# A K chunk of 128 features with the last 16 on row groups, and one pivot step per first-loop step

**Profiler page.** The page is one execution under the profiler, slowest core; times in us unless marked ns, Lnnn a source line. Parts: engine busy times, 40 slices in busy tenths (PEclk is TensorE's granted clock), DMA queues, the critical chain, the costliest instruction groups (busy, mean ns, idle before and its releaser), DMA issues.

```text
span 482.0 us, 12214 instructions
## 1 busy us (share of the span) xinstructions
PE 368.5 (76%) x5185; PEld 255.9 (53%) x5185; DVE 276.7 (57%) x887; ACT 120.4 (25%) x222; POOL 127.6 (26%) x236
## 2 busy tenths in 40 slices
PE   2675779774958888885899756875999388886896
PEld 1643444663947787774338324553467243555346
DVE  5836661639899967568614679866211725466501
ACT  1010110100300112122120157841213026663130
POOL 9501112213324431231604173013011213053103
PEclk9987775555786678788899895999999686999899
DMA  8900006749000000000000200000000000000001
GB/s 186 211 7 0 0 1 158 152 101 201 5 4 3 3 5 4 3 3 3 0 0 20 79 0 2 1 3 2 1 0 1 0 1 0 1 3 1 0 0 50
DMA packets 12981, 14.66 MB, mean 30 GB/s; under 512 B 5640, under 2 KB 11504, under 8 KB 12608
## 3 DMA queue, kind: packets, MB, share of 16 engines
q1 hardware_dynamic: 11644, 13.21, 12.4%
q10 hardware_dynamic: 1284, 0.68, 0.7%
HBM read 12.66 MB, written 1.22 MB: 29 GB/s over the span
## 4 chain that ended last, share of the span: by engine, by line
PE 53%; DVE 32%; issue 6%; POOL 5%; ACT 3%; POOLq 0%; DVEq 0%; ACTq 0%
PE ps L290 12%; PE ps L291 11%; PE ps L714 5%; PE ps L394 4%; DVE probs L773 3%; PE ps L592 3%; PE ps L311 2%; PE ps L456 2%; PE ps L320 2%; PE ps L305 2%; DVE xmT L930 2%; POOL rstd L1395 2%; DVE xmT L929 1%; DVE xn L909 1%; DVE W L809 1%
## 5 line engine op out<-in xcount | busy, mean ns | idle before, releaser
L1405 POOL TENSOR_TENSOR probs<-RD,dg 64x2 f32<-64x2 f32 x32 | 25.4, 795 | 144.9 <-DVE W L809 144.8
L1389 POOL TENSOR_TENSOR x<-x,delta 128x144 f32<-128x144 f32 x48 | 23.6, 493 | 120.9 <-DVE delta L1087 69.4
L305 PE MATMUL ps<-W,ident 64*64 64x66 f32 x128 | 17.2, 268 | 42.1 <-DVE W L809 41.7
L290 PE MATMUL ps<-xmT,w 128*128 128x512 f32 (+1 forms) x60 | 34.7, 663 | 11.8 <-DVE xmT L930 11.8
L305 PEld LDWEIGHTS ps<-W,ident 64*64 64x64 f32 x128 | 12.4, 166 | 49.9 <-DVE W L809 45.4
L1458 POOL COPY vexp<-qkv 32x144 f32<-32x144 f32 x64 | 24.0, 374 | 45.5 <-ACT qkv L1260 41.8
L1087 DVE TENSOR_TENSOR delta<-ps,gates 128x144 f32<-128x144 f32 x24 | 7.3, 306 | 46.6 <-PE ps L714 46.6
L290 PE MATMUL ps<-wq,xmT 128*128 128x432 f32 x48 | 29.0, 694 | 6.3 <-DVE xmT L930 2.7
L291 PE MATMUL ps<-xmT,w 128*128 128x512 f32 (+1 forms) x60 | 33.1, 635 | 0.0
L1301 ACT ACTIVATE probs<-probs 128x512 f32<-128x512 f32 (+1 forms) x24 | 13.5, 561 | 76.3 <-DVE probs L1019 76.3
L771 DVE TENSOR_SCALAR probs<-ps 128x1 f32<-128x1 f32 (+1 forms) x32 | 4.9, 155 | 47.8 <-PE ps L320 45.1
(11 more groups left out here) (188 smaller groups left out, 802.9 us busy)
## 6 DMA issues: line engine op xcount, KB each, us to landing
gates<-gate_scratch SPq DMA_DIRECT2D x12, 288.0 KB, 6.3
w<-fc_w_dram SPq DMA_DIRECT2D x6, 360.0 KB, 5.9
hT<-ada_w_dram SPq DMA_DIRECT2D x3, 540.0 KB, 5.8
gates<-rot_w_dram SPq DMA_DIRECT2D x1, 1280.0 KB, 13.1
wq<-qkv_w_dram SPq DMA_DIRECT2D x3, 270.0 KB, 6.4
EF<-rot_w_dram SPq DMA_DIRECT2D x1, 640.0 KB, 16.0
EG<-rot_w_dram SPq DMA_DIRECT2D x1, 640.0 KB, 17.9
x<-x_in_dram ACTq DMA_DIRECT2D x1, 576.0 KB, 7.2
```

The lines of the kernel that those rows point to most:

```text
L290: pe.matmul(dst, lhs(0, k0), rhs(0, k0), start=True, stop=False)
L305: mm = pe.matmul(ps[0:R, 7, ROW2 * i:ROW2 * i + R + 2], ident[0:R, k + i:k + i + 1].to_broadcast([R, R]), W[0:R, k:k + R + 2], start=True, ...
L1389: g.tensor_tensor(x[:, t, :], x[:, t, :], delta[:, t % 4, :], ALU.add).then_inc(done, 1)
L1405: link(g.tensor_tensor(isd[:, pair], RD[0:R, pair], dg[0:R, 2:3].to_broadcast([R, 2]), ALU.pow))
```

**Old kernel.**

| what | value |
|---|---|
| median of three runs | 490.58 us |
| the profiled execution's own time | 483.84 us |
| its span in the trace | 482.0 us |
| TensorE matmul busy | 368.5 us (76%) |
| VectorE busy | 276.7 us (57%) |
| ScalarE, GpSimd busy | 120.4 us, 127.6 us |

**Reference program.**

```python
# x: 32 sequences x 32 tokens x 144 features, c: 32 x 144
# layers L0, L1, L3 (one, two, three below): DiT blocks, 16 heads of 9
ada = silu(c) @ ada_w + ada_b                  # shift, scale, gate (twice)
x = x + gate_msa * attention(modulate(layernorm(x), shift_msa, scale_msa))
x = x + gate_mlp * mlp(modulate(layernorm(x), shift_mlp, scale_mlp))
# L0 attends over the 16 heads of one token, L1 (q and k normalised) and L3 over the 32 tokens.
# L2, between L1 and L3: a rotation in the 64-dimensional space that P (144 x 64) spans
A = skew(silu(c) @ W.T + b); rotation = expm(A)   # one 64 x 64 per sequence
# and an orthonormal basis of P
```

**Patch.** qkv and fc1 take features 0 to 127 as one K chunk. The other 16 and the bias row lie in groups of 32 rows, once per group, so that up to four matmuls of 32 rows can use the array's four row groups. Two qkv tiles, or up to four fc1 tiles, first get their main chunks and then their remainders. The transposes, the modulation tables and the two VectorE passes follow that layout; fc1 uses more PSUM banks in another order. The pivot chain has one step per step of the first loop in place of two, none in layer one's fc2, and one per step of layer two's attention; its scratch tiles move out of the attention's buffers.

```diff
-CH_START, CH_L1 = 3, 0
+REM = 32
+CH_START, CH_L1 = 3, 1
...
-        FC2_BANK = (6, 3)
+        FC2_BANK = (2, 3)
+        FC1_ORDER = [(0, m) for m in range(MC - 1)] + [(0, MC - 1), (1, MC - 1)] + [(1, m) for m in range(MC - 1)]
...
+                    pe.matmul(ps[:, QKV_BANK[n][t], 0:QKV], xmT[:, 0, t * P:(t + 1) * P], wq[:, s, 0, :],
+                              start=True, stop=False)
+
+                def qkv_rem(t):
+
+                    row = slice(t % B * REM, t % B * REM + REM)
+                    pe.matmul(ps[:, QKV_BANK[n][t], 0:QKV], xm_rem[row, t // HT, :], wq[row, s, 1, :],
+                              start=False, stop=True).then_inc(qkv_ps, 1)
+
+                def project_qkv(*tiles):
+                    for t in tiles:
+                        qkv_main(t)
+                    for t in tiles:
+                        qkv_rem(t)
...
                 for st in range(0 if n else ATT0):
                     chain(1)
                     if st < 2:
-                        project_qkv(HT + 2 * st)
+                        project_qkv(HT + 2 * st, HT + 2 * st + 1)
...
                     for e in EXPM_AT.get(st, ()):
                         expm(e, 0)
-                    chain(1)
...
+                def fc1_rem(g, h, m):
+
+                    row, rows = slice(REM * g, REM * g + REM), min(P, MLP - P * m)
+                    pe.matmul(ps[0:rows, fc1_bank(h, m), :], w1[row, s, 1, m * P:m * P + rows],
+                              xmT[row, 1, HTOK * h:HTOK * (h + 1)], start=False, stop=True).then_inc(h_ps, 1)
+
+                def fc1():
+                    pe.wait_ge(mod_done, 4 * n + 3)
+                    if n == 0:
+                        pe.wait_ge(ex_act, 3 + SQUARINGS)
+                    for m in range(MC - 1):
+                        fc1_main(0, m)
+                        if m < 2:
                             chain(1)
+                    ln_transpose(2 * n + 1, 1)
+                    for m in range(MC - 1):
+                        fc1_rem(m, 0, m)
+                    pe.wait_ge(mod_done, 4 * n + 4)
+                    for h in range(2):
+                        fc1_main(h, MC - 1)
+                    for h in range(2):
+                        fc1_rem(h, h, MC - 1)
+                    chain(1)
+                    for m in range(MC - 1):
+                        pe.wait_ge(gelu_done, 2 * MC * n + m + 1)
+                        fc1_main(1, m)
+                        chain(1)
+                    for m in range(MC - 1):
+                        fc1_rem(m, 1, m)
...
-                    chain(1)
+                    if n:
+                        chain(1)
...
+                v.tensor_tensor(dst, src, spread(sc), ALU.mult)
+                link(v.tensor_tensor(dst_rem, src_rem, spread(sc_rem), ALU.mult))
+                v.tensor_tensor(dst, dst, spread(sh), ALU.add)
+                v.tensor_tensor(dst_rem, dst_rem, spread(sh_rem), ALU.add).then_inc(mod_done, 1)
...
                         split_v(st - 3)
-                    chain(1)
                     beside_heads(st)
...
+                roots(4 if n == 1 else 0)
                 for t in range(0 if n else T, T):
                     add_delta(n, t, gated1, x_mid)
+                    roots(1)
```

More of the change, by code:

```diff
@@ L87, in fused_blocks @@
         gates = sb("gates", [P, NB, T, 2, D])
-        mod = sb("mod", [C, NB, 4, 2, SEQ])
+        mod = sb("mod", [P, NB, 4, SEQ])
+        mod_rem = sb("mod_rem", [P, NB, 2, 2 * B])
+        mod_rest = sb("mod_rest", [P, NB, 2, SEQ])
+        xm_rem = sb("xm_rem", [P, 2, P])
         bn = sb("bn", [P, T, 6])
@@ L116, in fused_blocks @@
         dg = sb("dg", [P, 4])
-        LiT = sb("LiT", [R, R])
         PT = sb("PT", [R, D])
         Pm = sb("Pm", [C, 2, R])
[L120 to L124, removed]
+        brow, rrow = sb("brow", [P, 2, R + 2]), sb("rrow", [P, 2, 2, R + 2])
+        row1, row2 = brow[:, 0], brow[:, 1]
+        sel, isd, SG = sb("sel", [R, R]), sb("isd", [R, 2]), sb("SG", [P, LCOLS])
         sgn = sb("sgn", [P, R])
@@ L131, in fused_blocks @@
         pol = EF[:, 1]
+        EF_flat = EF[:].rearrange("p a m r -> p (a m r)")
+        LiT, UT = EF_flat[0:R, 0:R], EF_flat[0:R, R:R + D]
+        U = EF_flat[0:C, 256:256 + 4 * R].rearrange("p (c i r) -> p c i r", c=2, i=2)
         kexp_flat = kexp[:].rearrange("p a c b h k -> p (a c b h k)")
@@ L202, in fused_blocks @@
         ATT0 = T + 6
-        FC2_BANK = (6, 3)
+        FC2_BANK = (2, 3)
+        FC1_ORDER = [(0, m) for m in range(MC - 1)] + [(0, MC - 1), (1, MC - 1)] + [(1, m) for m in range(MC - 1)]
         QKV_FIRST = (T, T, HT)
-        QKV_BANK = [[4 + t % 3 if t < QKV_FIRST[n] else 7 for t in range(T)] for n in range(NB)]
+        QKV_BANK = [[3 + t % 4 if t < QKV_FIRST[n] else 7 for t in range(T)] for n in range(NB)]
         O_BANK = (2, 3, 3)
@@ L209, in fused_blocks, with fc1_bank @@
         K_ACT = 3
+        def fc1_bank(h, m):
+            return 3 + m if m < MC - 1 else 1 + h
         def x_updates(n):
@@ L236, in _ @@
             sp.wait_ge(gseq_ps, 1)
+            sp.wait_ge(pads_set, 1)
             sp.dma_start(adaw[:, 0], ada_w[2]).then_inc(ld_ada[2], 16)
-            for w, src in ((wp, proj_w), (w1[0:KR], fc1_w), (w2, fc2_w)):
+            for w, src in ((wp, proj_w), (w1, fc1_w), (w2, fc2_w)):
                 sp.dma_start(w[:, 0], src[0]).then_inc(ld_w[0], 16)
@@ L268, in _ @@
                 load_gates(n)
-            sp.dma_start(wq[0:KR, 1], qkv_w[1]).then_inc(ld_wq[1], 16)
-            for w, src in ((wp, proj_w), (w1[0:KR], fc1_w), (w2, fc2_w)):
+            sp.dma_start(wq[:, 1], qkv_w[1]).then_inc(ld_wq[1], 16)
+            for w, src in ((wp, proj_w), (w1, fc1_w), (w2, fc2_w)):
                 sp.dma_start(w[:, 1], src[1]).then_inc(ld_w[1], 16)
             sp.wait_ge(m_ps, T)
-            sp.dma_start(wq[0:KR, 0], qkv_w[2]).then_inc(ld_wq[2], 16)
-            for w, src in ((wp, proj_w), (w1[0:KR], fc1_w), (w2, fc2_w)):
+            sp.dma_start(wq[:, 0], qkv_w[2]).then_inc(ld_wq[2], 16)
+            for w, src in ((wp, proj_w), (w1, fc1_w), (w2, fc2_w)):
                 sp.dma_start(w[:, 0], src[2]).then_inc(ld_w[2], 16)
@@ L359, in modulation @@
                 for i, kind in enumerate((0, 1, 3, 4)):
[L360 to L364, removed]
+                    chunked(ps[:, 6, i * SEQ:(i + 1) * SEQ], lambda kc, k: w[0:k, kc, kind * D:kind * D + P],
+                            lambda kc, k: sT[0:k, kc, :], padded=False)
+                for i, kind in enumerate((3, 4)):
+                    for kc in range(2):
+                        k = C + 1 - kc
+                        for g in range(B):
+                            pe.matmul(ps[REM * g:REM * g + REM, 6, (4 + i) * SEQ:(5 + i) * SEQ],
+                                      w[0:k, kc, kind * D + D - REM:kind * D + D], sT[0:k, kc, :],
+                                      start=kc == 0, stop=kc == 1)
+                for kind in range(2):
+                    for kc in range(2):
+                        k = C + 1 - kc
+                        for g in range(B):
+                            if n == 0:
+                                seqs = sT[0:k, kc, :].rearrange("p (h q b) -> p h q b", h=2, q=2)[:, :, g // 2, :]
+                            else:
+                                seqs = sT[0:k, kc, :].rearrange("p (h q b) -> p h q b", h=2, q=B)[:, :, g, :]
+                            col = 6 * SEQ + 16 * kind
+                            mm = pe.matmul(ps[REM * g:REM * g + REM, 6, col:col + (8 if n else 16)],
+                                           w[0:k, kc, kind * D + D - REM:kind * D + D], seqs, start=kc == 0, stop=kc == 1)
                 mm.then_inc(ada_ps, 1)
@@ L447, in ln_transpose @@
                 for t in range(HT * h, HT * h + HT):
-                    for c in range(2):
-                        dst = ps[0:C, 2 * h + c, (t % HT) * P:(t % HT + 1) * P]
-                        if i == 0:
[L451 to L456, removed]
+                    if i == 0:
+                        unit = ps[:, 2 * h, t % HT // 2 * 2 * P:(t % HT // 2 + 1) * 2 * P]
+                        pe.matmul(unit.rearrange("p (x e y) -> p e x y", e=2, y=HEADS)[:, t % 2], xn[:, t, 0:P],
+                                  ident[:].rearrange("p (b x s) -> p x b s", x=8, s=4), start=True, stop=True)
+                    else:
+                        pe.transpose(ps[:, 2 * h, t % HT * P:(t % HT + 1) * P], xn[:, t, 0:P], ident[:, :])
+                for t in range(HT * h, HT * h + HT if i % 2 else HT * h):
+                    for g in range(B):
+                        mm = pe.matmul(ps[REM * g:REM * g + REM, 1, t % HT * P:(t % HT + 1) * P], xn[:, t, D - REM:D],
+                                       ident[:, :], start=True, stop=True)
+                for e in range(0 if i % 2 else 1 if i else 2):
+                    for g in range(B):
+                        dst = ps[REM * g:REM * g + REM, 1, P * h:P * h + P]
```

(112 more changed lines are left out.)

27 lines of the change are left out of this document (11 added, 16 removed).

**Predicted.** Time was taken to go where one in-order engine waits for another, with TensorE the limit in the MLPs. Terms -44 + 13 + 22 - 15 = -24 us gave 467 us, range 448 to 482.

**After the run.** Change in run time: +2.0%.

The kernel became slower: 497.71 us, median of four runs (495.43 to 500.72), against 489.55 us; the ratio is 1.020, with a 95% interval from 1.015 to 1.026. Ratios leave disturbed executions out, so a median of all runs can stand higher than its ratio says.

A forecast was written before the change was run, and what follows sets the result against it.

The forecast's parts named there:

- The first loop: Layer one's first loop: removing 14 pivot steps of 4.16 us saves 58 us, three quarters of it counted, -44 us.
- Layer one's MLP: Layer one's MLP: seven full pivot steps for one full and three light, +19 us, less 6 us from fc1, +13 us.
- Layer two's attention: Layer two's attention: eight full pivot steps of about 2.95 us of VectorE and a few light, some wait filled, +22 us.
- fc1 of layers two and three: MLPs of layers two and three: 20 chunks become 10 and three concurrent groups, saving 6 us each.
- qkv of layer three: Layer three's qkv: saves about 1.5 us, as does layer two's, both within the -15 us term.
- The strongest way to the other side: First loop loses only some 20 us, layer two's pivot steps cost +33, row groups don't overlap: near 503 us; slower 0.08.

**Why the prediction was wrong.**

Main cause: the pivot steps cost more where they went than they had cost where they were. With the moved steps alone, in the old layout, the kernel took 496.75 us against 488.0 us (ratio 1.018); with the new layout and the steps in their old places 488.62 us (1.0025). In the moved-steps kernel the first loop ended 41.4 us earlier, layer one's MLP grew by 23.8 us and layer two's qkv and attention by 27.9 us.

That is why the kernel became slower. The forecast missed more by the other half. It gave the moved steps -44 + 19 + 22 = -3 us and the layout, in fc1 and qkv of the three layers, -6 - 15 = -21 us; alone, the steps measured +8.75 us and the layout +0.6 us. So about 22 us of the miss are the layout's saving, which did not come, and about 12 us the price of the steps. Term by term, from the traces of the kernels before and after:

**The first loop, forecast -44 us: right in kind, a little too large.** It ended 37.0 us earlier, 2.6 us for each of 14 steps and not the 3.1 us that three quarters of 4.16 us make. The dependent VectorE operations of the second step had stood between two broadcasts with TensorE waiting; with one step they lie beside the matrix products.

**Layer one's MLP, forecast +13 us (+19 for the steps, -6 for fc1): the -6 failed.** The stretch grew by 23.2 us. A step's price was about right: with the moved steps alone fc1 (its first matmul to that of fc2) took 40.5 us where it had taken 22.9, +17.5 us. But with the new layout as well it took 42.7 us, no less. A cycle of 4.2 us at the full clock, and 5.0 us at half, is set by the dependent chain, and TensorE has just one fc1 tile per cycle to fill the wait; making that tile one chunk and not two only lengthened the wait. In the kernel after, the low clock (0.70 in the stretch, where it had been 0.95) added some 0.8 us to some of the cycles; it isn't the main part, since the moved steps alone grew the stretch by 23.8 us at a clock of 0.83. The rest of the growth, 6.3 us there and 3.4 us in the kernel after, came in fc2, where the forecast had put nothing.

**Layer two's attention, forecast +22 us, with -1.5 in qkv: undersized.** The stretch grew by 28.6 us. VectorE's busy time in it rose by 20.9 us (48.55 to 69.43), and that the forecast had; TensorE's share it put at nothing. Yet TensorE's idle time hardly changed (19.6 to 20.5 us), and its busy time rose by 27.8 us (47.16 to 74.91). The added broadcasts and the basis's last products are some 13 us of that, as their groups in the trace add up; the other 15 us are an estimate of what the fall of the clock from 0.88 to 0.64 cost the other matmuls. With VectorE's part of those steps made light (the basis is then another one) and every broadcast kept, the stretch fell from 95.4 to 78.7 us and the kernel to 484.0 us (ratio to the kernel before 0.989 in place of 1.020). So VectorE's work is behind the larger part of the price, but mostly not as waits: 13.6 of those 16.7 us are the same matmuls done sooner at a clock of 0.78. With the upper and lower broadcasts side by side the stretch fell by 4.1 us, at a clock of 0.69.

**fc1 of layers two and three, forecast -6 us each: half of it came.** 3.6 and 3.2 us. TensorE's busy time fell by 5.3 and 4.9 us, and four remainders on four row groups do run together, 1.07 us for the four; but its idle time rose by 1.7 us in each. fc1 reaches its second half sooner, and then waits for VectorE's transposed and modulated tokens: in layer two their last pass ended at 358.73 us, just ahead of the next chunk at 358.77 us.

**qkv of layer three, forecast -1.5 us: the sign was wrong, and this is the largest single miss.** The stretch of qkv and attention grew by 12.1 us. In its loop each tile has one remainder alone, so a 32-row matmul replaces a 128-row one of the same columns and saves nothing (1.80 us against 1.81 us for a chunk); and the clock stays at 1.2 GHz. From 410 to 439 us TensorE was busy 27.90 of 29.00 us at a granted clock of 0.50:

```profile
410.00:439.00 29.00, 27.90 (x166) 11.20 (x166) 10.19 (x21) 11.86 (x21) 1.24 (x4) 0.50 0.00 1
```

With these four remainders on 128 rows, everything else as with the pivot steps in their old places, the stretch fell from 73.2 to 63.3 us and the kernel from a ratio of 1.0025 to 0.987 (it then adds other tiles' remainders, so this shows what the clock cost and is no version to use). The forecast read a chunk as equally long with 72 rows or 128; both ran padded to 128 rows there, and what the padding did for the clock wasn't asked. The Trainium skill, page "TensorE: Matmul & The Clock Gate", section "What's actually happening", says that "the default state is throttled, and activity releases the throttle". Taken as busy time, this trace does not agree: 96% busy and not released. The measurement decides: here four matmuls on 128 rows in place of 32 made the difference. Whether it is the rows themselves, or the change between matmuls of two forms that goes with them, no run separates.

**The rotation, not in the forecast**, became 3.2 us shorter. It did so with the layout alone too (22.0 to 18.4 us) and not with the moved steps alone (23.0 us); why is not shown.

**The strongest way to the other side**, forecast at 503 us, was a first loop that gives back only 20 us. The end fell on that side, but not by that way: the loop gave 37 us. Its sum, -20 + 33, also left out layer one's MLP, for which the forecast itself had +19 us; with that it comes to about 523 us.

Not settled: why the clock fell in layer two. It fell with the 128-row qkv as well, 0.59 for the moved steps alone, so the 32-row remainders are not its reason; upper broadcasts on 128 rows brought it only to 0.69, lighter work on VectorE to 0.78.

**What to carry to other kernels.**

Price a dependent chain where it will land, on every engine that it uses: ask which engine has slack there, what TensorE has to run between two steps, and at which clock. Where a chain set the pace, as in layer one's MLP, work saved beside it saved no time. Here a matmul on fewer rows was cheaper only when others ran beside it; alone it took as long, and the clock stayed at half speed where padded rows had let it rise. Test the two halves of a change apart: here one was a loss of 1.8% and the other, forecast as the whole gain, was worth nothing (ratio 1.0025), because one stretch lost what the others saved.

**What the runs showed of the hardware.**

- One 32-row remainder of 432 columns took the same time as a 128-row chunk: 1.80 and 1.81 us at 1.2 GHz. Four of 512 columns on four row groups took 1.07 us together, where one 128-row chunk took 0.91 us.
- Changing four matmuls from 32 to 128 rows, with the same instructions and columns, brought TensorE's clock back from half to full speed: a chunk fell from 1.81 to 0.99 us, and the mean clock of the stretch rose from 0.73 to 0.85.
- Padding made TensorE faster: with the upper pivot broadcast on 128 rows in place of 64, it ran beside the lower one (starts 0.01 us apart and not 0.63, a step's broadcasts 0.98 us and not 1.79), and the kernel went from a ratio of 1.020 to 1.003, with a small rise of the clock in it. The Trainium skill, page "TensorEngine Tiling (Array Packing)", section "Key Properties", says that a change of tiling mode drains TensorE; that pair of starts agrees with it.
- TensorE's granted clock rose when VectorE had less to do: in layer two's qkv and attention, with 14.1 us less work on VectorE and the same 662 matmuls, from 0.64 to 0.78. The reason is not shown.
